# A decoder layer on one core: the attention mask moves from a VectorE addition into the score matmuls' bank

## The chip, the core and the metric

The kernel runs on one core of one Trainium2 chip. The metric is the device time of one execution in microseconds (us). TensorE is called PE here (PEld is its weight load), VectorE DVE, ScalarE ACT, GpSimd POOL, and SyncE SP. A bank is one of the core's eight matmul result buffers, 128 partitions by 512 float32.

## The reference, cut to what matters

Eight sequences of 128 tokens with 256 channels go through a windowed attention of 16 heads, a scan over time, and a gated feed-forward, each followed by a layer norm. The change touches the attention alone:

```
Q, K, V = (lora_proj(h, w..., A..., B..., 1/16) for each)     # h: normed x, 16 heads of 128
Q, K = rope(Q), rope(K)
valid = (j <= i) & (j >= i - 64 + 1)
mask = where(valid, 0, -inf)
attn = softmax(Q @ K^T / sqrt(128) + mask)
out = lora_proj(attn @ V, wo, ...)
```

## The kernel before, in words

The attention is cut into 32 units: a unit is one head for a group of four sequences (GB = 4, so 4 x 128 = 512 columns). Heads go in 8 pairs, and a pair has four units, c = 0 to 3 (group c // 2, head c % 2). Every engine runs the same list of slots s = 0 to 31; slot s works on unit s - 1's softmax, unit s - 2's transposed probabilities and unit s - 3's output while it projects unit s. Slots 4 to 27 are a hardware loop over pairs 1 to 6, the others are written out. Each engine's order is fixed by its own code, and semaphores join the engines; nothing is scheduled at run time.

Weights are split into a high and a low float32r part, and a product is three matmuls (lines 337 to 339). In a slot PE projects Q and K of unit s (12 matmuls of 512 columns into two banks of a ring of four), then does `scores` of unit s - 1 into `s_bank` (four float32 matmuls of 128 columns), then `turn_probs`, `out_project`, and what the slot's c adds: `lora_v` at c = 0, `values` (24 matmuls of 256 columns) at c = 1 and 3, `lora_o` and three `spline_weights` matmul pairs at c = 2, LoRA products for the next weights at c = 2 and 3, and last `probs_v`. A matmul into a ring bank waits on `blk_free` until the bank's previous user was read; the first bank of a new pair's Q was last used by the values of slot c = 3, which DVE copies out at L908 (`v_now`).

DVE does, in slot order: the cosine half of rope for Q (`cosine`, L871), `mask_scores` of unit s - 1 (L930 adds the mask, constant `cst[:, 1, :]`, to the scores and writes `prob`; L935 takes the negated row maximum `neg_max` of `prob`), the cosine for K, the two rope additions (L893, `q_t` and `k_t`), the reciprocal of the row sums (L942), and then what c adds: `w_sum` (L879), `v_now` (L908), `made` (L917, spline pieces), `ot_lo`, `fw_lo` and `lb` (all L864), `acc` (L902). ACT makes the half-swapped copies for rope (`turned`, L624 and L625), copies `pt` (L667), does the exponentials of a unit as four instructions (L645: in and out are `prob`, with a row sum), and the high parts (L630, L655, L661, L673). POOL multiplies by the sine (L1271), normalises `prob` (L1281) and makes some low parts (L1277).

`s_bank` may be written anew once `masked` says that L930 has read it.

Of the kernel before, what the change touches and what calls it, by code (L numbers as in the profile page):

```python
# [21 lines left out]
F32R = mybir.dt.float32r  # L22
I32 = mybir.dt.int32
ALU = mybir.AluOpType
ACT = mybir.ActivationFunctionType
AX = mybir.AxisListType

P = 128
B, T, D = 8, 128, 256
# [6 lines left out]
GB = B // GROUPS  # L36
GT = GB * T
DC = D // P
UNITS = PAIRS * GROUPS * 2
# [5 lines left out]
LORA_SCALE = 1.0 / RANK  # L45
NO_STATE = -1e38
FORGET = -2e38
MASKED = -3e38


RING = 4
# [36 lines left out]
def wait_for(engine, sem, count):  # L88

    if isinstance(count, int) and count <= 0:  # L90
        return
    engine.wait_ge(sem, count)


def decoder_layer(nc, x, ctx_t, small, consts, lora_a, lora_b, w_qkv, w_o, knots, spline, piece, out):
    with ExitStack() as stack:
        def sb(name, shape, dt=F32):
            return stack.enter_context(nc.sbuf_tensor(name, shape, dt))

        def ps(name):  # L100
            return stack.enter_context(nc.psum_tensor(name, [P, 512], F32))

        def sem(name):
            return stack.enter_context(nc.semaphore(name))
# [7 lines left out]
        cst = sb("cst", [P, 9, P])  # L112
        sm = sb("sm", [P, 3, DC])
        phi = sb("phi", [P, 3, P], F32R)
        ident = cst[:, 0, :]
        rope_cos = [cst[:, 2, :], cst[:, 4, :]]
        rope_sin = [cst[:, 3, :], cst[:, 5, :]]
# [16 lines left out]
        prob = [sb(f"prob{n}", [P, GB, T]) for n in range(2)]  # L134
# [5 lines left out]
        neg_max = sb("neg_max", [P, GB])  # L140
# [49 lines left out]
        s_bank = ps("s_bank")  # L190
# [8 lines left out]
        got_ident, got_cst = sem("got_ident"), sem("got_cst")  # L199
# [16 lines left out]
        fw_hi_ready, fw_ready = sem("fw_hi_ready"), sem("fw_ready")  # L216

        turned_ready, q_ready, k_ready = sem("turned_ready"), sem("q_ready"), sem("k_ready")
        scores_ready, masked, max_ready, exp_ready = sem("scores_ready"), sem("masked"), sem("max_ready"), sem("exp_ready")
        inv_ready, prob_ready = sem("inv_ready"), sem("prob_ready")  # L220
        pt_full, pt_ready = sem("pt_full"), sem("pt_ready")
        ot_full, ot_hi_ready, ot_ready = sem("ot_full"), sem("ot_hi_ready"), sem("ot_ready")
# [110 lines left out]
        def _(pe):  # L333
# [72 lines left out]
            def scores(u, par):  # L406

                wait_for(pe, q_ready, u + 1)
                wait_for(pe, k_ready, u + 1)
                wait_for(pe, masked, u)  # L410
                for b in range(GB):
                    mm = pe.matmul(s_bank[:, T * b:T * b + T], q_t[par][:, b, :], k_t[par][:, b, :],  # L412
                                   start=True, stop=True)
                mm.then_inc(scores_ready, 1)

            def turn_probs(u, par):
# [67 lines left out]
            def x_to_features(g, banks, full):  # L484

                for dc in range(DC):
                    for j in range(GB):
                        b = GB * g + j
                        wait_for(pe, x_normed, b + 1)
                        mm = pe.transpose(banks[dc][:, T * j:T * j + T], acc[:, b, P * dc:P * dc + P], ident)  # L490
                    mm.then_inc(full, 1)

            pe.wait_ge(got_ident, 16)
            x_to_features(0, (ring[0], ring[3]), blk_full)
            pe.wait_ge(la_ready, 1)
            pe.wait_ge(lb_ready, 1)
# [34 lines left out]
            def y_to_tokens(g):  # L531

                wait_for(pe, y_ready, DC * (g + 1))
                if g == 0:
                    wait_for(pe, masked, UNITS)
                    wait_for(pe, ot_ready, UNITS)
                for j, bank in enumerate((s_bank, to_bank)):
                    for n in range(2):
                        b = 2 * j + n
                        for c in range(DC):  # L540
                            mm = pe.transpose(bank[:, 256 * n + P * c:256 * n + P * c + P], y_t[c][:, b, :], ident)
                    mm.then_inc(y_full, 1)
# [69 lines left out]
        def _(act):  # L612
            copy = nc.scalar.activation
# [25 lines left out]
            def exponentials(u, par):  # L639

                wait_for(act, max_ready, u + 1)

                wait_for(act, inv_ready, u)
                for b in range(GB):
                    ins = copy(prob[par][:, b, :], prob[par][:, b, :], ACT.Exp,  # L645
                               bias=neg_max[:, b:b + 1], scale=1.0, accum_out=row_sum[:, b:b + 1])
                ins.then_inc(exp_ready, 1)

# [74 lines left out]
            def sum_squares(g):  # L723
                wait_for(act, (got_x0, got_x1)[g], 16)
                for b in range(GB * g, GB * g + GB):
                    if b:
                        act.wait_ge(squared, b)
                    copy(squares[:, :], x_raw[:, b, :], ACT.Square, accum_out=sum_sq[:, b:b + 1]).then_inc(squared, 1)

            def x_high(g, banks, full, full_before, ready):  # L730
                act.wait_ge(got_small, 16)
                for dc in range(DC):
                    act.wait_ge(full, full_before + dc + 1)
                    copy(xt_hi[:, dc, GT * g:GT * g + GT], banks[dc][:, :], ACT.Copy, scale=sm[:, 0, dc:dc + 1]
                         ).then_inc(ready, 1)

            sum_squares(0)

            act.wait_ge(got_la, 48)
# [113 lines left out]
        def _(dve):  # L853
            v = nc.vector
# [11 lines left out]
            def cosine(p, c, m):  # L866
                k = (BLK_Q, BLK_K)[m][c]

                wait_for(dve, blk_mid, mid_at(p, k) + 1)
                wait_for(dve, (q_ready, k_ready)[m], 4 * p + c)  # L870
                v.tensor_tensor(straight[m][:, :, :], ring[k % RING][:, :].rearrange("p (b t) -> p b t", b=GB),  # L871
                                rope_cos[m].unsqueeze(1).to_broadcast([P, GB, T]), ALU.mult).then_inc(blk_free, 1)
# [49 lines left out]
                dst, src = weight_views(w, p, 1)  # L922
                low(dst, src, weight_views(w, p, 0)[0]).then_inc(fw_ready, 1)

            def mask_scores(u, par):


                wait_for(dve, scores_ready, u + 1)
                wait_for(dve, pt_full, u - 1)
                v.tensor_tensor(prob[par][:, :, :], s_bank[:, :].rearrange("p (b t) -> p b t", b=GB),  # L930
                                cst[:, 1, :].unsqueeze(1).to_broadcast([P, GB, T]), ALU.add).then_inc(masked, 1)
                wait_for(dve, masked, u + 1)

                wait_for(dve, exp_ready, u)
                v.tensor_reduce(neg_max[:, :], prob[par][:, :, :], AX.X, ALU.max, negate=True  # L935
                                ).then_inc(max_ready, 1)

            def invert_sums(u):
# [9 lines left out]
            def slot(s, p, c):  # L948
                static = isinstance(s, int)
                active = not static or s < UNITS  # L950
                last = static and s == UNITS - 1
                if active:
                    cosine(p, c, 0)
                if not static or 0 <= s - 1 < UNITS:
                    mask_scores(s - 1, (c + 1) % 2)
                if active:
                    cosine(p, c, 1)
                    add_rotated(s, p, c, 0, q_ready)
                    add_rotated(s, p, c, 1, k_ready)
                if not static or 0 <= s - 1 < UNITS:  # L960
                    invert_sums(s - 1)
                if last:
                    low_out(s - 2)
                if active:
                    if c == 0:
                        sum_weights(4 * p + 2, 0, BLK_LV, block_at(p, BLK_LV), w_raw[:, 2, :], got_w, 16 * (p + 1))
                    if c in (1, 3):
                        new_values(p, c // 2, 0)
                        new_values(p, c // 2, 1)
                    if c == 2:  # L970
                        sum_weights(4 * p + 3, 1, BLK_LWO, block_at(p, BLK_LWO), wo_raw[:, :], got_wo, 16 * (p + 1))
                    if c == 1:
                        lora_low(p + 1)
                    if c == 2:
                        for w in range(3):
                            second_piece(p, w)
                    if c == 3 and (not static or p + 1 < PAIRS):
                        sum_weights(4 * p + 5, 1, BLK_LQK1, block_at(p, BLK_LQK1), w_raw[:, 1, :], got_w, 16 * (p + 2))
                if c == 0 and (not static or s >= 4):

                    add_to_acc(s - 3, p - 1, 0)
                if (not static or 0 <= s - 2) and not last:
                    low_out(s - 2)
                if active and c == 2 and (not static or p + 1 < PAIRS):
                    sum_weights(4 * p + 4, 0, BLK_LQK0, block_at(p, BLK_LQK0), w_raw[:, 0, :], got_w, 16 * (p + 2))
                if c == 2 and (not static or s >= 4):

                    add_to_acc(s - 3, p - 1, 1)
                if active and c == 2:
                    for w in range(3):  # L990
                        low_spline(p, w)
# [198 lines left out]
                                       ).then_inc(down_added, 1)  # L1190
                dve.wait_ge(down_added, 2 * g + j + 1)

            mask_scores(UNITS - 1, 1)

            add_to_acc(UNITS - 3, PAIRS - 1, 0)
            dve.wait_ge(acc_added, 1 + 4 * (PAIRS - 1) + 2)
# [287 lines left out]
def constant_tables(phi):  # L1484
# [12 lines left out]
    i, j = np.arange(T)[:, None], np.arange(T)[None, :]  # L1497
    consts[:, 1] = np.where((j <= i) & (j >= i - WINDOW + 1), 0.0, MASKED)
    for w in range(3):
# [70 lines left out]
```

## Time and profile before

| | |
|---|---|
| time, three runs | 455.12, 455.82, 456.26 us (median 455.82) |
| profiled execution: span from its first to its last instruction | 451.3 us |
| its own time around that span | not listed apart; the median is 4.5 us above the span |
| busy: PE, DVE, ACT, POOL | 82%, 84%, 58%, 54% |
| mean granted TensorE clock | 0.940 |

How to read it: a busy share is an average over a start, the attention's slots (the last scores are at 317.4 us), the time scan and the feed-forward. Matmuls overlap in the pipe, so a row's duration is longer than the step from its start to the next one's start. The start-to-start step is what a matmul costs in a dense stretch. "[2.22 <-DVE v_now L908]" says that the engine stood idle for 2.22 us before this instruction, and what ended that.

### The profile page before, as it was taken

What the parts mean: (1) busy time and instruction counts of PE and PEld (TensorE: products, weight loads), DVE (VectorE), ACT (ScalarE), POOL (GpSimd) and SP (SyncE); (2) the same over time, 40 slices, a digit from 0 to 9 for tenths busy, and PEclk for the clock granted to TensorE, in tenths of its full rate; (3) what the DMA queues carried; (4) which work ended last, traced back from release to release, by engine and by line L of the source; (5) the groups of instructions that cost most, each with busy time, mean ns of one, the idle gap of its engine ahead of it and who ended that gap; (6) DMA issues with size and microseconds to landing.
All of it is one profiled execution on the core that took longest, in us unless ns stands there. A gap on an engine that the chain in (4) does not pass through costs nothing. (4 is left out here: it accounts for less than half of the span.)

```text
span 451.3 us, 7985 instructions
## 1 busy us (share of the span) xinstructions
PE 372.2 (82%) x2384; PEld 333.3 (74%) x2384; DVE 380.1 (84%) x588; ACT 260.4 (58%) x637; POOL 245.6 (54%) x202
## 2 busy tenths in 40 slices
PE   0786999989989989998998997999720298969993
PEld 0574999969979878997997987898620286858883
DVE  1679899979989996998997899999799999985534
ACT  4565777667858756766884875678243075212220
POOL 2365667547647645754763764585235429941422
PEclk9998999989999999999998999999985578998998
DMA  8711121102201201210210120000000000000101
GB/s 239 217 70 54 36 71 54 37 0 96 61 0 70 76 12 39 83 35 0 96 61 0 70 68 19 1 1 1 1 0 0 0 1 1 0 1 0 48 0 47
DMA packets 9794, 18.81 MB, mean 42 GB/s; under 512 B 1648, under 2 KB 5616, under 8 KB 9776
## 3 DMA queue, kind: packets, MB, share of 16 engines
q1 hardware_dynamic: 9344, 18.00, 12.8%
q10 hardware_dynamic: 432, 0.59, 0.4%
q8 instruction: 9, 0.15, 0.1%
q14 instruction: 9, 0.07, 0.1%
HBM read 17.53 MB, written 1.05 MB: 41 GB/s over the span
## 5 line engine op out<-in xcount | busy, mean ns | idle before, releaser
L1271 POOL TENSOR_TENSOR turned<-turned,cst 128x512 f32<-128x512 f32 x64 | 85.5, 1351 | 18.2 <-ACT turned L625 17.7
L645 ACT ACTIVATE prob<-prob,neg_max 128x128 f32<-128x128 f32 x128 | 49.8, 391 | 38.4 <-DVE neg_max L935 38.4
L1281 POOL TENSOR_TENSOR prob<-prob,row_inv 128x512 f32<-128x512 f32 x32 | 33.3, 1042 | 66.7 <-DVE row_inv L942 66.7
L337 PE MATMUL ring<-xt_hi,wqk_hi 128*128 128x512 f32 x128 | 55.7, 435 | 15.5 <-DVE v_now L908 13.3
L871 DVE TENSOR_TENSOR straight<-ring,cst 128x512 f32<-128x512 f32 x64 | 43.7, 682 | 16.1 <-ACT turned L625 16.1
L338 PE MATMUL ring<-xt_lo,wqk_hi 128*128 128x512 f32 x128 | 53.0, 414 | 0.0
L339 PE MATMUL ring<-xt_hi,wqk_lo 128*128 128x512 f32 x128 | 52.6, 411 | 0.0
L624 ACT ACTIVATE turned<-ring 64x512 f32<-64x512 f32 x64 | 38.1, 595 | 14.1 <-PE ring L339 12.3
L337 PEld LDWEIGHTS ring<-xt_hi,wqk_hi 128*128 128x128 f32 x128 | 25.6, 200 | 22.0 <-DVE v_now L908 12.0
L337 PE MATMUL wo_bank<-wo_hi,ot_hi 128*128 128x256 f32 x128 | 38.8, 303 | 3.3 <-DVE ot_lo L864 3.3
L625 ACT ACTIVATE turned<-ring 64x512 f32<-64x512 f32 x64 | 37.8, 590 | 0.7
L337 PE MATMUL ring<-wv_hi,xt_hi 128*128 128x256 f32 x128 | 35.9, 281 | 1.4 <-POOL wv_lo L1277 1.4
L430 PE MATMUL to_bank<-pt,v_now 128*128 128x128 f32 x256 | 35.2, 281 | 1.5 <-ACT pt L667 1.5
L339 PE MATMUL wo_bank<-wo_hi,ot_lo 128*128 128x256 f32 x128 | 36.1, 282 | 0.0
L338 PE MATMUL wo_bank<-wo_lo,ot_hi 128*128 128x256 f32 x128 | 36.1, 282 | 0.0
L412 PEld LDWEIGHTS s_bank<-k_t,q_t 128*128 128x128 f32 x256 | 33.3, 191 | 3.6 <-issue 1.0
L339 PE MATMUL ring<-wv_hi,xt_lo 128*128 128x256 f32 x128 | 35.8, 280 | 0.0
L338 PE MATMUL ring<-wv_lo,xt_hi 128*128 128x256 f32 x128 | 35.7, 279 | 0.0
L430 PEld LDWEIGHTS to_bank<-pt,v_now 128*128 128x128 f32 x256 | 32.7, 196 | 2.8 <-ACT pt L667 2.0
L1277 POOL TENSOR_TENSOR wqk_lo<-w_sum,wqk_hi 128x512 fp32r<-128x512 f32 x15 | 19.4, 1294 | 27.2 <-ACT wqk_hi L630 21.2
L412 PE MATMUL s_bank<-k_t,q_t 128*128 128x128 f32 x256 | 33.8, 275 | 0.1
L825 ACT ACTIVATE v_now<-ring 128x512 f32<-128x512 f32 x16 | 9.6, 598 | 38.8 <-PE ring L339 38.8
(170 smaller groups left out, 1156.6 us busy)
## 6 DMA issues: line engine op xcount, KB each, us to landing
w_raw<-in_w_qkv_dram SPq DMA_DIRECT2D x8, 768.0 KB, 4.1
lb_raw<-in_lora_b_dram SPq DMA_DIRECT2D x27, 96.0 KB, 2.1
wo_raw<-in_w_o_dram SPq DMA_DIRECT2D x8, 256.0 KB, 2.6
spline_tab<-in_spline_dram SPq DMA_DIRECT2D x24, 64.0 KB, 1.8
x_raw<-in_x_dram SPq DMA_DIRECT2D x2, 512.0 KB, 7.1
second<-in_piece_dram SPq DMA_DIRECT2D x8, 128.0 KB, 2.1
v_t<-in_ctx_t_dram SPq DMA_DIRECT2D x1, 1024.0 KB, 11.9
knot_rows<-in_knots_dram SPq DMA_DIRECT2D x8, 96.0 KB, 1.9
```

Source lines behind the costliest of these rows:

```text
L337: pe.matmul(dst, lh, rh, start=first, stop=False, skip_group_check=True)
L338: pe.matmul(dst, lh, rl, start=False, stop=False, skip_group_check=True)
L339: return pe.matmul(dst, ll, rh, start=False, stop=last, skip_group_check=True)
L412: mm = pe.matmul(s_bank[:, T * b:T * b + T], q_t[par][:, b, :], k_t[par][:, b, :], start=True, stop=True)
L430: mm = pe.matmul(to_bank[:, T * b:T * b + T], v_now[g][:, b, DH * hh:DH * hh + DH], pt[:, b, :], start=True, stop=True)
L624: copy(flat[0:64, :], bank[64:128, :], ACT.Copy)
L625: copy(flat[64:128, :], bank[0:64, :], ACT.Copy).then_inc(blk_mid, 1)
L645: ins = copy(prob[par][:, b, :], prob[par][:, b, :], ACT.Exp, bias=neg_max[:, b:b + 1], scale=1.0, accum_out=row_sum[:, b:b + 1])
L871: v.tensor_tensor(straight[m][:, :, :], ring[k % RING][:, :].rearrange("p (b t) -> p b t", b=GB), rope_cos[m].unsqueeze(1).to_broadcast([P ...
L1271: gp.tensor_tensor(turned[m][:, :, :], turned[m][:, :, :], rope_sin[m].unsqueeze(1).to_broadcast([P, GB, T]), ALU.mult).then_inc(turned_re ...
L1277: gp.tensor_tensor(dst, w_sum[:, parity, :], high.bitcast(F32), ALU.subtract).then_inc(w_ready, 1)
L1281: gp.tensor_tensor(prob[par][:, :, :], prob[par][:, :, :], row_inv[:, :].unsqueeze(2).to_broadcast([P, GB, T]), ALU.mult).then_inc(prob_re ...
```

## The change

A copy of the identity and the mask is kept as float32r (`unit_mask`), made once by ACT at the start. In `scores`, PE first multiplies the identity with the mask, repeated four times over the 512 columns, which overwrites `s_bank` with the mask; the four score matmuls then accumulate on it. DVE's addition is gone, the maximum reads `s_bank` and the exponentials read `s_bank` too and write `prob`. PE therefore waits for the last exponentials (`exp_ready`) before it writes `s_bank`, and the exponentials take over the wait for `pt_full`, which protects `prob`. The masked value becomes -(2^127).

```
-MASKED = -3e38
+MASKED = -(2.0 ** 127)
...
+        unit_mask = sb("unit_mask", [P, 2, P], F32R)
...
                 wait_for(pe, q_ready, u + 1)
                 wait_for(pe, k_ready, u + 1)
-                wait_for(pe, masked, u)
+                wait_for(pe, exp_ready, u)
+                pe.matmul(s_bank[:, :], unit_mask[:, 0, :], unit_mask[:, 1, :].unsqueeze(1).to_broadcast([P, GB, T]),
+                          start=True, stop=False, skip_group_check=True)
                 for b in range(GB):
                     mm = pe.matmul(s_bank[:, T * b:T * b + T], q_t[par][:, b, :], k_t[par][:, b, :],
-                                   start=True, stop=True)
+                                   start=False, stop=True, skip_group_check=True)
...
             pe.wait_ge(got_ident, 16)
+            pe.wait_ge(mask_cast, 1)
...
                 wait_for(act, inv_ready, u)
+
+                wait_for(act, pt_full, u - 1)
                 for b in range(GB):
-                    ins = copy(prob[par][:, b, :], prob[par][:, b, :], ACT.Exp,
+                    ins = copy(prob[par][:, b, :], s_bank[:, T * b:T * b + T], ACT.Exp,
                                bias=neg_max[:, b:b + 1], scale=1.0, accum_out=row_sum[:, b:b + 1])
...
+            act.wait_ge(got_ident, 16)
+            copy(unit_mask[:, :, :], cst[:, 0:2, :], ACT.Copy).then_inc(mask_cast, 1)
             sum_squares(0)
...
-            def mask_scores(u, par):
+            def max_scores(u):
                 wait_for(dve, scores_ready, u + 1)
-                wait_for(dve, pt_full, u - 1)
-                v.tensor_tensor(prob[par][:, :, :], s_bank[:, :].rearrange("p (b t) -> p b t", b=GB),
-                                cst[:, 1, :].unsqueeze(1).to_broadcast([P, GB, T]), ALU.add).then_inc(masked, 1)
-                wait_for(dve, masked, u + 1)
                 wait_for(dve, exp_ready, u)
-                v.tensor_reduce(neg_max[:, :], prob[par][:, :, :], AX.X, ALU.max, negate=True
+                v.tensor_reduce(neg_max[:, :], s_bank[:, :].rearrange("p (b t) -> p b t", b=GB), AX.X, ALU.max, negate=True
```

PE at the scores of the loop's slot c = 0, before (the last projection of K, then the scores):

```order
L338 MATMUL ring<-xt_lo,wqk_hi 128x512
L339 MATMUL ring<-xt_hi,wqk_lo 128x512
L92 REGISTER_ALU [waits k_ready,q_ready]
L412 MATMUL s_bank<-k_t,q_t 128x128 [waits masked]
L412 MATMUL s_bank<-k_t,q_t 128x128 x3
L92 REGISTER_ALU [waits prob_ready]
L421 MATMUL to_bank<-cst,prob 128x128 [waits ot_ready]
```

One matmul of 512 columns comes in ahead of the four, and the wait is for the exponentials. The same place in the changed kernel (its lines 340 and 341 are 338 and 339 of before, 416 is 412):

```order
L340 MATMUL ring<-xt_lo,wqk_hi 128x512
L341 MATMUL ring<-xt_hi,wqk_lo 128x512
L92 REGISTER_ALU [waits k_ready,q_ready]
L413 MATMUL s_bank<-unit_mask 128x512 [waits exp_ready]
L416 MATMUL s_bank<-k_t,q_t 128x128 x4
L92 REGISTER_ALU [waits prob_ready]
L425 MATMUL to_bank<-cst,prob 128x128 [waits ot_ready]
```

Nothing else moves on PE: this stands in each of the 32 units. On DVE, from the last spline low part of slot c = 2 through the softmax of slot c = 3 to the copies `v_now`, before:

```order
L864 TENSOR_TENSOR fw_lo<-made,fw_hi 128x8x32
L92 REGISTER_ALU
L871 TENSOR_TENSOR straight<-ring,cst 128x512
L930 TENSOR_TENSOR prob<-s_bank,cst 128x512
L935 TENSOR_REDUCE neg_max<-prob 128x4
L92 REGISTER_ALU
L871 TENSOR_TENSOR straight<-ring,cst 128x512
```

What follows is the same both times: the cosine for K, the two rope additions, the reciprocal, `v_now`. The changed kernel at this place (880, 940 and 873 are 871, 935 and 864 of before):

```order
L873 TENSOR_TENSOR fw_lo<-made,fw_hi 128x8x32
L92 REGISTER_ALU
L880 TENSOR_TENSOR straight<-ring,cst 128x512
L940 TENSOR_REDUCE neg_max<-s_bank 128x4
L92 REGISTER_ALU
L880 TENSOR_TENSOR straight<-ring,cst 128x512
```

The addition alone is gone, and the maximum has another source.

## Rows read from the trace of the kernel before

**Rows 1.** The page, part 1 (engine, busy, share) and part 2 (40 slices, tenths).

```profile
PE 372.2 (82%) x2384; PEld 333.3 (74%) x2384; DVE 380.1 (84%) x588; ACT 260.4 (58%) x637; POOL 245.6 (54%) x202
...
PEclk9998999989999999999998999999985578998998
```

**Rows 2.** Waits, whole span: who waited for whom, us in total, times, longest.

```profile
PE ring L337 <- DVE v_now L908: 13.3, 6, 2.3
...
PE ring L368 <- DVE lb L864: 3.8, 1, 3.8
...
ACT squares L728 <- DMA x_raw<-in_x_dram: 3.3, 1, 3.3
```

**Rows 3.** Timeline of PE over slots c = 2 and 3 (start us, us).

```profile
223.01 0.40 PE L337 MATMUL ring<-xt_hi,wqk_hi 128*128 128x512 f32 x1
223.24 0.39 PE L338 MATMUL ring<-xt_lo,wqk_hi 128*128 128x512 f32 x1
...
230.22 0.40 PE L403 MATMUL ring<-coef_lo,phi 96*128 96x512 f32 x1
...
243.09 0.80 PE L337 MATMUL ring<-xt_hi,wqk_hi 128*128 128x512 f32 x1 [2.22 <-DVE v_now L908]
```

**Rows 4.** Timeline of DVE in the same stretch.

```profile
231.61 0.46 DVE L917 COPY_PREDICATED made<-second,ring 128x256 f32<-128x256 int32 x1 [0.52 <-ACT made L655]
...
234.35 4.26 DVE L864 TENSOR_TENSOR fw_lo<-made,fw_hi 128x256 f32 x3
...
239.14 0.67 DVE L930 TENSOR_TENSOR prob<-s_bank,cst 128x512 f32<-128x512 f32 x1
239.84 0.69 DVE L935 TENSOR_REDUCE neg_max<-prob 128x4 f32<-128x512 f32 x1
...
242.24 0.17 DVE L942 RECIPROCAL row_inv<-row_sum 128x4 f32<-128x4 f32 x1
242.34 1.29 DVE L908 COPY v_now<-ring 128x512 f32<-128x512 f32 x2
```

**Rows 5.** Busy in slot c = 0 after two of six stalls; the clock follows the engines.

```profile
92.64:100.91 8.27, 8.27 (x46) 7.31 (x47) 4.94 (x9) 4.69 (x12) 4.32 (x4) 0.79 0.00 0
131.04:137.75 6.71, 6.71 (x47) 6.17 (x47) 4.93 (x9) 4.70 (x12) 4.24 (x4) 1.00 0.00 0
```

**Rows 6.** Timeline of ACT before the third spline piece.

```profile
230.52 0.63 ACT L630 ACTIVATE wo_hi<-w_sum 128x512 fp32r<-128x512 f32 x1 [0.50 <-DVE w_sum L879]
231.06 0.37 ACT L655 ACTIVATE made<-ring 128x256 f32<-128x256 f32 x1
```

**Rows 7.** Groups by line and shape: count, busy us, mean ns of one.

```profile
L871 DVE TENSOR_TENSOR straight<-ring,cst 128x512 f32<-128x512 f32 x64 | 43.7, 682 | 16.1 <-ACT turned L625 16.1
...
L935 DVE TENSOR_REDUCE neg_max<-prob 128x4 f32<-128x512 f32 x32 | 22.0, 686 | 1.6
...
L667 ACT ACTIVATE pt<-to_bank 128x512 f32<-128x512 f32 x32 | 19.2, 600 | 7.4 <-PE to_bank L421 6.9
...
L630 ACT ACTIVATE wqk_hi<-w_sum 128x512 fp32r<-128x512 f32 x16 | 10.1, 631 | 12.2 <-DVE w_sum L879 11.4
```

**Rows 8.** Timeline of PE at two other pauses, in slot 29 and the feed-forward.

```profile
293.14 0.63 PE L421 MATMUL to_bank<-cst,prob 128*128 128x128 f32 x4 [0.94 <-DVE ot_lo L864]
...
397.27 0.33 PE L541 MATMUL s_bank<-cst,k_t 128*128 128x128 f32 x1 [1.84 <-DVE straight L1137]
```

**Rows 9.** Timeline of PE and DVE where the attention ends.

```profile
318.87 0.28 PE L339 MATMUL wo_bank<-wo_hi,ot_lo 128*128 128x256 f32 x1
...
319.19 1.29 DVE L902 TENSOR_TENSOR acc<-wo_bank,acc 128x512 f32<-128x512 f32 x2
```

**Rows 10.** DMA of the first 20 us: KB, us from issue to landing.

```profile
cst<-in_consts_dram ACTq DMA_DIRECT2D x1, 128.0 KB, 3.1
```

**Rows 11.** Timeline: DVE's low parts in slot 2; POOL's start in the loop's c = 2.

```profile
48.03 1.28 DVE L864 TENSOR_TENSOR fw_lo<-made,fw_hi 128x256 fp32r<-128x256 f32 x3
...
234.03 1.27 POOL L1277 TENSOR_TENSOR wqk_lo<-w_sum,wqk_hi 128x512 fp32r<-128x512 f32 x1 [1.49 <-ACT wqk_hi L630]
```

More of the change, by code:

```diff
@@ L218, in decoder_layer @@
         turned_ready, q_ready, k_ready = sem("turned_ready"), sem("q_ready"), sem("k_ready")
-        scores_ready, masked, max_ready, exp_ready = sem("scores_ready"), sem("masked"), sem("max_ready"), sem("exp_ready")
+        scores_ready, max_ready, exp_ready = sem("scores_ready"), sem("max_ready"), sem("exp_ready")
+        mask_cast = sem("mask_cast")
         inv_ready, prob_ready = sem("inv_ready"), sem("prob_ready")
@@ L534, in y_to_tokens @@
                 if g == 0:
-                    wait_for(pe, masked, UNITS)
+                    wait_for(pe, exp_ready, UNITS)
                     wait_for(pe, ot_ready, UNITS)
@@ L954, in slot @@
                 if not static or 0 <= s - 1 < UNITS:
-                    mask_scores(s - 1, (c + 1) % 2)
+                    max_scores(s - 1)
                 if active:
@@ L1191, in add_down @@
                 dve.wait_ge(down_added, 2 * g + j + 1)
-            mask_scores(UNITS - 1, 1)
+            max_scores(UNITS - 1)
             add_to_acc(UNITS - 3, PAIRS - 1, 0)
```

## The prediction

> **What bounds the kernel now.** The page comes first: PE and DVE are both above 80% busy, so shares alone don't say which of them the removed addition (DVE) or the added matmul (PE) is paid on [rows 1]. The waits do. In the attention PE stands idle for one thing that recurs: L337, a new pair's first projection, waits for `v_now` L908, 13.3 us in 6 waits of up to 2.3 [rows 2]. Apart from those six, PE runs dense from slot 2 to slot 28, so there a matmul added to PE costs its full step.
>
> The timelines show why PE waits. In slot c = 2 the DVE runs into a wait for ACT's `made` and starts the third piece at 231.61; from there it never pauses until `v_now` at 242.34, with `fw_lo` (4.26), the mask addition at 239.14, the maximum at 239.84 and the reciprocal at 242.24 in between [rows 4]. PE restarts at 243.09 after 2.22 us of idle [rows 3]. So the stall's end is set by DVE's chain, and one of the four additions of a pair, the one of slot c = 3, lies in it. The other three lie before the wait for `made`.
>
> The stalls have a second price. After the first, slot c = 0 takes 8.27 us at a mean granted clock of 0.79; after the second 6.71 us at 1.00 [rows 5]. PE ran dense before both stalls. The six take turns (the other four repeat these two rows): three are followed by a stretch at 1.2 GHz, three are not. One such stretch costs 8.27 - 6.71 = 1.56 us.
>
> **The change part by part.**
>
> *The mask matmul.* No row has it, but it has the shape of L337 to L339 (float32r, 512 columns), whose starts are 0.23 apart, 223.01 to 223.24, though each row lasts 0.40 [rows 3]. I take 0.23, since its neighbours on both sides are matmuls and it overlaps with them; the other bound is 0.40. There are 32.
>
> *The addition.* The maximum started 239.84 - 239.14 = 0.70 after the addition and can now start in its place, as slot c = 3's scores are done by then. That is 0.70 per unit of DVE time.
>
> *The maximum from the bank.* L935 takes 686 ns from SBUF; L871, as many elements read from a bank, 682 [rows 7]. So I take no difference; the other bound is that the new maximum and its exponentials use up the 0.70 again. The Trainium skill, "VectorE: DVE Perf Modes", section on the TRN2 errata, gives a DVE instruction a fixed cost of 58 cycles from SBUF and 120 from PSUM at 0.96 GHz, which speaks against this step. By it each maximum would be 62 / 0.96 = 65 ns longer, an estimate from that page, and the sum 0.4 us higher over the six stalls. The rows show no such difference, and the sum goes by them.
>
> *The exponentials from the bank.* ACT's copy of 512 elements takes 600 ns from a bank (L667) and 631 from SBUF (L630) [rows 7], so four of them gain 0 to 0.1 us. I take 0: the reciprocal behind them stands on DVE behind the K rope addition, which is done at about the same time. Their new wait for `pt_full` is for transposes two units old and costs nothing.
>
> *PE's new wait, `exp_ready` in place of `masked`.* It would hold up everything behind the scores on PE. In the latest case, c = 3, the exponentials end just before the reciprocal at 242.24, and PE's next scores come after 243.09 plus a slot's twelve projections of 0.23, at 245.9. Nothing waits.
>
> *The start.* ACT's new copy needs `cst`, which lands 3.1 us after its issue as ACT's first transfer [rows 10]; ACT then still waits for `x_raw`, 3.3 us in all [rows 2]. The copy (about 0.5 us) lies in that wait: 0. Without the cover it would be 0.5 us.
>
> *The stall.* The chain from the wait for `made` gets 0.70 shorter. Does the wait itself move? Before, ACT made the third piece at 231.06 because it stood behind `wo_hi` at 230.52, which waited for DVE's `w_sum` [rows 6]; that comes earlier now, as the addition of slot c = 2 is gone ahead of it. Then PE's spline matmul sets it: it ends at 230.22 + 0.40 = 230.62, with the mask matmul of slot 2 at 230.85, and ACT could start about 0.05 to 0.1 later, near 230.92. That is 0.14 earlier than 231.06. So, from slot 2's start, `v_now` comes 0.84 earlier and PE arrives 2 x 0.23 = 0.47 later (mask matmuls of slots 2 and 3; unrounded 0.233). The stall falls from 2.22 to 2.22 - 0.84 - 0.47 = 0.91.
>
> *The sum.* From slot to slot:
> - Start to first stall: PE is held once by `lb` in slot 2, for 3.8 us [rows 2], which hides the mask matmul there. Those of slots 3 to 7 lie behind it: five, +1.17. The first stall gives back 1.31: -0.14.
> - Five pairs from stall to stall: four mask matmuls, +0.93, against -1.31: -0.38 each, -1.9 together.
> - The clock: pauses of 0.94 and 1.84 us elsewhere [rows 8] were followed by no stretch at 1.2 GHz, so a pause of 0.91 should not be either: -3 x 1.56 = -4.7.
> - Behind the last stall: five mask matmuls, +1.17; slot 29's wait of 0.94 [rows 8] goes, since it is for DVE's `ot_lo`, behind slot 28's addition: +0.2.
> - The last unit: the addition's 0.70 buys nothing, since DVE's `acc` at 319.19 waits for PE's matmul that starts at 318.87 and lasts 0.28 [rows 9]: 0. What comes behind, scan and feed-forward, is unchanged.
>
> Together -0.14 - 1.9 - 4.7 + 0.2 = -6.5: the span goes from 451.3 to 444.8, and the median, which lies 4.5 above the span, from 455.82 to 449.3. Two thirds of the gain are clock, not DVE time.
>
> **The rivals.**
>
> *The clock keeps falling* (0.12). If where a pause lies matters more than its length, three of the shorter pauses can still draw it. For: equal stalls of 2.2 did and did not. Against: the 1.84 pause that didn't. The sum without the clock's term is -1.8: 454.0.
>
> *It falls at all six stalls: slower* (0.07). The pairs get shorter, and nothing in the rows says that the pauses keep taking turns. Each added stretch is +1.56, so six make -1.8 + 4.7 = +2.9: 458.7. It decides from the fifth on: with four it would be -0.3, no change (0.06), 455.5. The Trainium skill, "TensorE: Matmul & The Clock Gate", on HAM oscillation, describes a kernel whose TensorE clock is throttled anew at every wait between its groups of matmuls, which speaks for this rival. The trace agrees for three of its six stalls only.
>
> *The bank is slower to read* (0.10). If the maximum and the exponentials from the bank use up the 0.70, the stall is 2.22 - 0.14 - 0.47 = 1.61, below 1.84, so the clock still stays up. Each stall then gives 0.61, and the sum is 1.17 - 0.61 + 5 x (0.93 - 0.61) + 0.2 - 4.7 = -2.3: 453.5. Against it are the 682 and 686 ns.
>
> *The low parts slip ahead of POOL: much faster* (0.07). `fw_lo` x3 takes 4.26 in the loop and 1.28 in slot 2 [rows 4, 11], where DVE starts it before POOL's `wqk_lo`; in the loop it starts 0.32 after POOL does, at 234.35 against 234.03. Had DVE's chain moved ahead by that much, the stall would be gone altogether: six times 0.91 more, 443.8. Against: both sides hang on the same ACT instructions behind 231.06, so they move together.
>
> **How the numbers follow.** Forecast 449.3 with 0.58; its own range, from a mask matmul up to 0.1 us dearer and a chain off by 0.3 per stall, and one clock stretch more or less in the feed-forward, is 447 to 451.5. The cases add up: 0.58 + 0.12 + 0.07 + 0.06 + 0.10 + 0.07 = 1. To hold 8 in 10 the range must take in the slow bank and the lasting clock: 446.0 to 454.6. About 0.3%, 1.4 us, is what a measurement here tells from no change. Faster are the forecast, the slow bank, the low parts' case and most of the lasting clock (454.0 is 0.4% below): 0.83. The same: 0.10. Slower: 0.07.
>
> **What would show it.** In the changed profile: mask matmuls in 0.23 steps before the scores, no L930, six PE waits for `v_now` of 0.9 instead of 2.2, a granted clock of 1.00 in every slot c = 0 of the loop, `fw_lo` still 4.3, the maximum at 0.69. It is wrong if the pauses stay near 2 us, if a slot c = 0 runs below full clock, or if PE waits ahead of the mask matmul.

## The result, and the profile of the changed kernel

The changed kernel takes 443.44 us, the median of four runs (443.13 to 445.4); before took 455.76 beside it (455.12 to 456.26). The ratio is 0.9751, with a 95% interval of 0.9726 to 0.9777: 2.5% faster. That is 5.9 us below the forecast and 2.6 below the lower end of its range. The profiled execution took 443.55 us, with a span of 441.8 and a mean granted clock of 0.953.

The page of the changed kernel, parts 1 and 2, against [rows 1]:

```profile
PE 372.0 (84%) x2416; PEld 335.8 (76%) x2416; DVE 365.2 (83%) x556; ACT 257.2 (58%) x638; POOL 244.8 (55%) x202
...
PEclk9999999999999999999999999999885588999998
```

PE has 32 more matmuls and DVE 32 fewer instructions. PE's busy time did not rise all the same (372.2 to 372.0). One reason stands in the clock row: the dips in the attention have gone, so its matmuls take less time. A second, waits that were counted as busy, is shown further down.

The waits of the changed kernel over the whole span (us in total, times, longest), against [rows 2]:

```profile
DVE made L926 <- ACT made L662: 6.9, 8, 0.9
...
DVE neg_max L940 <- PE s_bank L416: 6.4, 17, 0.4
...
PE ring L339 <- DVE v_now L917: 5.8, 6, 1.0
```

There are still six waits of PE for `v_now`, now 5.8 us together where they were 13.3. DVE, with less to do, waits more itself: for ACT's `made` (6.9 us for 4.0 before), and for the scores (6.4 for 2.6).

The timeline of PE over slots c = 2 and 3 of the changed kernel (start us, us), against [rows 3]:

```profile
188.98 0.56 PE L354 MATMUL ring<-lb,la 96*128 96x128 f32 x4
189.37 0.44 PE L339 MATMUL ring<-xt_hi,wqk_hi 128*128 128x512 f32 x1
...
191.99 0.40 PE L341 MATMUL ring<-xt_hi,wqk_lo 128*128 128x512 f32 x1
192.22 0.40 PE L413 MATMUL s_bank<-unit_mask 128*128 128x512 f32 x1
192.45 1.05 PE L416 MATMUL s_bank<-k_t,q_t 128*128 128x128 f32 x8
...
200.46 0.50 PE L339 MATMUL ring<-xt_hi,wqk_hi 128*128 128x512 f32 x1 [0.95 <-DVE v_now L917]
```

And the timeline of DVE in the same stretch, against [rows 4]:

```profile
189.74 0.45 DVE L926 COPY_PREDICATED made<-second,ring 128x256 f32<-128x256 int32 x1 [0.84 <-ACT made L662]
...
192.49 4.26 DVE L873 TENSOR_TENSOR fw_lo<-made,fw_hi 128x256 f32 x3
196.67 0.67 DVE L880 TENSOR_TENSOR straight<-ring,cst 128x512 f32<-128x512 f32 x1
197.27 0.67 DVE L940 TENSOR_REDUCE neg_max<-s_bank 128x4 f32<-128x512 f32 x1
...
199.75 1.25 DVE L917 COPY v_now<-ring 128x512 f32<-128x512 f32 x2
```

Slot c = 3 begins at 189.37; the row ahead of it is taken up below. The mask matmul starts 0.23 after the last projection and the scores 0.23 after it. The maximum follows the cosine directly. From the third piece to `v_now` DVE needs 199.75 - 189.74 = 10.01 us, where it needed 10.73. PE's pause is 0.95, where it was 2.22.

The windows over slot c = 0 behind the first, the fourth and the last of the six pauses (length, then PE, PEld, DVE, ACT, POOL busy, and the clock), against [rows 5]:

```profile
91.56:98.51 6.95, 6.95 (x47) 6.36 (x48) 5.06 (x9) 5.00 (x14) 4.27 (x4) 1.00 0.00 0
...
200.46:207.39 6.93, 6.93 (x47) 6.34 (x48) 5.04 (x9) 5.00 (x14) 4.26 (x4) 1.00 0.00 0
...
273.16:280.09 6.93, 6.93 (x48) 6.33 (x48) 6.72 (x18) 4.24 (x10) 4.56 (x4) 1.00 0.01 2
```

All six, these and the three between them, last 6.93 to 6.95 us at 1.00. None is at 1.2 GHz.

The groups by line and shape (count, busy us, mean ns of one), against [rows 7]:

```profile
L652 ACT ACTIVATE prob<-s_bank,neg_max 128x128 f32<-128x128 f32 x128 | 45.2, 370 | 21.9 <-DVE neg_max L940 21.8
...
L940 DVE TENSOR_REDUCE neg_max<-s_bank 128x4 f32<-128x512 f32 x32 | 21.9, 683 | 6.4 <-PE s_bank L416 6.4
```

The maximum from the bank takes 683 ns, from SBUF it took 686. The Trainium skill, "VectorE: DVE Perf Modes", TRN2 errata, would have made it 65 ns longer, an estimate from that page; the trace disagrees, and the measurement decides.

**Where the spans part.** By PE's slots, the profiled executions compare as follows.

| stretch | before | after | difference | forecast |
|---|---|---|---|---|
| start to the end of the first pause | 92.64 | 91.56 | -1.08 | -0.14 |
| first to last pause's end | 188.92 | 181.60 | -7.32 | -6.6 |
| from there to the end | 169.7 | 168.6 | -1.1 | +0.2 |
| span | 451.3 | 441.8 | -9.5 | -6.5 |

The median fell by 12.3. The 2.8 that the spans don't show are the base's, as the first experiment tells.

### The profile page after: what moved, and what is told of

The parts are those of the page before. It is cut to its first block and busy times, and to the rows that moved or that the text cites. A ratio compares the mean times of both kernels' runs of the same rounds, so it can differ in the third digit from the quotient of the medians.

```text
span 441.8 us, 7994 instructions
## 1 busy us (share of the span) xinstructions
PE 372.0 (84%) x2416; PEld 335.8 (76%) x2416; DVE 365.2 (83%) x556; ACT 257.2 (58%) x638; POOL 244.8 (55%) x202
## 3 DMA queue, kind: packets, MB, share of 16 engines
q1 hardware_dynamic: 9344, 18.00, 13.3%
HBM read 17.53 MB, written 1.05 MB: 42 GB/s over the span
## 5 line engine op out<-in xcount | busy, mean ns | idle before, releaser
L339 PE MATMUL ring<-xt_hi,wqk_hi 128*128 128x512 f32 x128 | 53.8, 420 | 7.7 <-DVE v_now L917 5.8
L652 ACT ACTIVATE prob<-s_bank,neg_max 128x128 f32<-128x128 f32 x128 | 45.2, 370 | 21.9 <-DVE neg_max L940 21.8
L340 PE MATMUL ring<-xt_lo,wqk_hi 128*128 128x512 f32 x128 | 51.3, 401 | 0.0
L341 PE MATMUL ring<-xt_hi,wqk_lo 128*128 128x512 f32 x128 | 51.1, 399 | 0.0
L339 PEld LDWEIGHTS ring<-xt_hi,wqk_hi 128*128 128x128 f32 x128 | 24.6, 193 | 13.5 <-DVE v_now L917 5.7
```

What stands on the lines that cost most here:

```text
L339: pe.matmul(dst, lh, rh, start=first, stop=False, skip_group_check=True)
L340: pe.matmul(dst, lh, rl, start=False, stop=False, skip_group_check=True)
L341: return pe.matmul(dst, ll, rh, start=False, stop=last, skip_group_check=True)
L652: ins = copy(prob[par][:, b, :], s_bank[:, T * b:T * b + T], ACT.Exp, bias=neg_max[:, b:b + 1], scale=1.0, accum_out=row_sum[:, b:b + 1])
```

## The experiments

In the expectations, theory A is the prediction's mechanism: DVE's chain ends the pause, long pauses draw the clock down, and the profiled execution of before was a quick one. The rivals are stated with each. Ratios are to the kernel before, run beside each group: medians 455.15 us for the first four, 455.31 for the next four, 454.41 for the last two.

**1. before_again: nothing is edited.** It asks what lies between span and time, and how often the clock falls.

> The kernel before, unchanged, so that each of its executions shows its span and granted clock. Theory A (the profiled execution of before was a quick one): time and span differ by about 1.8 us as they do in the changed kernel, so executions of 455.8 us have spans near 454, at a granted clock below 0.940, because they hold more stretches at 1.2 GHz than the three of the profiled one. Theory B (the change took time out of what lies around the span): the spans are 451.3 at 0.940, and time minus span is 4.5 us.

Measured: 455.07 us (453.58 to 455.75), ratio 1.0008 (0.9987 to 1.003). Its profiled execution took 455.57 us with a span of 453.6: 2.0 between them. In all further runs of before the two are 2.0 to 2.1 apart, and in four of the changed kernel 1.8. So the given profile, 451.3, belongs to an execution of about 453.3, not of 455.82. Its windows over slots c = 0 behind the first three pauses, columns as above:

```profile
93.69:101.94 8.25, 8.25 (x46) 7.30 (x47) 4.93 (x9) 4.69 (x12) 4.32 (x4) 0.79 0.00 0
132.09:140.33 8.24, 8.24 (x46) 7.34 (x47) 4.94 (x9) 4.69 (x12) 4.30 (x4) 0.79 0.00 0
170.47:177.19 6.72, 6.72 (x47) 6.18 (x47) 4.95 (x9) 4.71 (x12) 4.23 (x4) 1.00 0.00 0
```

The fourth and the sixth were at 1.2 GHz too: four of six, with other pauses than in the given profile, and two in a row. They don't take turns. The stretch behind the sixth pause cost nothing in the end: slots 28 to 30 take 25.76 us with it and 25.79 in the given profile without it, because slot 29 then takes 9.26 for 10.40, without its wait of 0.94 [rows 8], and slot 30 8.40 for 8.70. First to last pause it takes 188.86 us (given profile: 188.92); the 2.3 more of span lie ahead of the first pause (+1.05) and behind the last (+1.28).

**2. mask_matmul_alone: before with the mask matmul added.** The scores overwrite it, and DVE's addition stays; `unit_mask` is made as in the changed kernel.

```
+                pe.matmul(s_bank[:, :], unit_mask[:, 0, :], unit_mask[:, 1, :].unsqueeze(1).to_broadcast([P, GB, T]),
+                          start=True, stop=True, skip_group_check=True)
                 for b in range(GB):
```

> Before, with the mask matmul put in front of the scores, which overwrite it; the addition on DVE stays. Theory A (a step of 0.234 us, and the clock falls by the length of a pause): the six pauses of PE fall from 2.2 to 1.75 us, below the 1.84 that drew no stretch at 1.2 GHz, so the clock stays at 1.00 in slot c = 0. The mask matmuls cost about +3.7 us, the clock gives back 4.7 to 7.5: 452 to 455. Rival (the clock falls at these pauses whatever their length): 459 to 460. Rival (a mask matmul costs its row's 0.40): one more microsecond per pair than either.

Measured: 455.58 us (453.25 to 456.57), ratio 1.0013 (0.9991 to 1.0035): the same as before. Its waits, and its windows over slot c = 0 behind the first two pauses:

```profile
PE ring L339 <- DVE v_now L915: 11.8, 6, 2.0
```

```profile
92.65:101.04 8.39, 8.39 (x48) 7.45 (x48) 4.93 (x9) 4.68 (x12) 4.30 (x4) 0.81 0.00 0
131.42:138.38 6.96, 6.96 (x48) 6.37 (x48) 4.95 (x9) 4.70 (x12) 4.24 (x4) 1.00 0.00 0
```

The pause shrank to 1.96, not to 1.75, since the mask matmul of slot c = 2 made that slot only 0.04 longer (8.78 for 8.74): it lies in a wait that PE had there already. Only this first one of the six stretches was at 1.2 GHz. A pair at full clock takes 37.33 us, 0.49 more than before's 36.84. So 32 more matmuls cost about what the clock gives back; the expected 452 to 455 was just missed. The profile is that of the fastest of ten executions, at a mean granted clock of 0.943 where the others have 0.935 to 0.939, so the others may hold more stretches at 1.2 GHz than this one shows.

**3. addition_off_alone: after without the mask matmul.** The scores aren't masked, so every token attends to all others.

```
-                pe.matmul(s_bank[:, :], unit_mask[:, 0, :], unit_mask[:, 1, :].unsqueeze(1).to_broadcast([P, GB, T]),
-                          start=True, stop=False, skip_group_check=True)
...
-                                   start=False, stop=True, skip_group_check=True)
+                                   start=True, stop=True)
```

> The changed kernel without the mask matmul: scores are not masked, which leaves out the causal window of the attention. DVE and ACT do what they do in the changed kernel. Theory A: the pauses are 0.95 + 2 x 0.234 = 1.4 us, no stretch at 1.2 GHz, and a pair is 0.47 shorter than in the changed kernel: 0.7 before the first stall, 5 x 0.47 between stalls, 1.2 behind: 443.4 - 4.2 = 439.2. Rival (the mask matmul is hidden everywhere): 443.4. Rival (pauses of 1.4 draw the clock down again): 444 to 449.

Measured: 441.11 us (439.02 to 442.21), ratio 0.969 (0.9639 to 0.9741). A pair takes 35.63 us, 0.67 less than after's 36.30. Slots c = 0, 1 and 2 are 0.22 to 0.23 shorter each; in c = 3 PE's shorter work only lengthens the pause. Its waits:

```profile
PE ring L339 <- DVE v_now L915: 7.1, 6, 1.3
```

The pause is 1.17, not the expected 1.4: without the mask matmul of slot c = 2, PE's spline matmul ends earlier, ACT's `made` with it, and DVE's chain starts 0.22 earlier. So with the additions gone the chain that ends the pause begins on PE, and a mask matmul ahead of it is paid whole. None of the six stretches was at 1.2 GHz. The time is 1.9 above the expected 439.2: from first to last pause the profile takes 178.22 us, 3.4 less than after, but 0.4 more ahead of the first pause and 1.5 more behind the last.

**4. pause_filled: before, with one slot's products repeated.** In slot c = 3, PE computes the probabilities times V three times, into the same place.

```
-                for b in range(GB):
+                for b in [*range(GB)] * (3 if fill else 1):
```

> Before, with the four matmuls of probs_v done three times over in slots c = 3 (the same values each time): PE's own pause before a new pair is filled by 1.6 of its 2.2 us, and nothing else changes; masks, additions and stall ends stay where they were. Theory A (the pauses draw the clock down): no stretch at 1.2 GHz in the loop, and the time falls by 4.7 to 7.5 us less 1.6 for slot 3, where there is no pause: 449.9 to 452.7. Rival (the slow stretches have nothing to do with the pauses): 455.8 to 457.4, with clock 0.79 in some slots c = 0.

Measured: 451.0 us (450.09 to 451.75), ratio 0.9917 (0.989 to 0.9944): faster with more work. Its waits, and its windows behind the first and the last pause:

```profile
PE ring L337 <- DVE v_now L908: 2.7, 6, 0.5
```

```profile
95.52:102.23 6.71, 6.71 (x47) 6.17 (x47) 4.93 (x9) 4.89 (x13) 4.22 (x4) 1.00 0.00 0
...
279.85:286.53 6.68, 6.68 (x47) 6.14 (x47) 6.43 (x17) 3.71 (x7) 4.50 (x4) 1.00 0.00 0
```

All six slots c = 0 are at full clock. Slot 3 has no pause to fill and grew from 9.68 to 11.46; without that +1.78 the gain is 4.15 + 1.78 = 5.9 us, or 3.8 stretches of 1.56. This measures the clock's price by itself: the pause of 2.2 us draws it down, and with all but 0.4 of it filled by work of no use the clock stayed up.

**5. addition_back_c3 and 6. addition_back_c2: after, with DVE's addition done again in one slot of four.** Its output isn't read; with c = 2 in place of 3 it is the other kernel.

```
+                if par is not None:
+                    wait_for(dve, pt_full, u - 1)
+                    v.tensor_tensor(prob[par][:, :, :], s_bank[:, :].rearrange("p (b t) -> p b t", b=GB),
+                                    cst[:, 1, :].unsqueeze(1).to_broadcast([P, GB, T]), ALU.add)
...
-                    max_scores(s - 1)
+                    max_scores(s - 1, (c + 1) % 2 if c == 3 else None)
```

> The changed kernel with DVE's addition put back in slots c = 3 alone (its result is overwritten by the exponentials). Theory A (the addition of c = 3 lies in the chain that ends PE's pause): the pauses grow from 0.95 by 0.70 to 1.65 us, too short to draw the clock down each time: 6 x 0.70 = 4.2 more than the changed kernel's 443.4, 447.6, and up to 3 us more if some still draw it. Rival (DVE is the bound everywhere, so any addition costs its 0.70): the same here, so the run with c = 2 decides.

> The same with the addition put back in slots c = 2 alone, seven of them on the path at most. Theory A (it lies before the wait for made, and counts only through DVE's w_sum, for which PE waits a little in slot c = 2, and through made): 0.15 to 0.3 per pair, 444.5 to 445.5, slots c = 2 longer by 0.1 to 0.2, pauses at about 1.0 to 1.1. Rival (DVE is the bound): 447.6, with pauses of 1.65.

Measured with c = 3: 449.13 us (446.04 to 452.42), ratio 0.9857 (0.9789 to 0.9925). The pause is 1.54 and a pair 36.90, 0.60 longer; it is 0.60 and not 0.70 because here the maximum doesn't read what the addition writes, and starts 0.60 after it. The windows of its slots c = 0 behind the last two pauses, of 1.54 and 1.64:

```profile
241.04:247.97 6.93, 6.93 (x47) 6.35 (x48) 5.05 (x9) 4.99 (x14) 4.26 (x4) 1.00 0.00 0
278.02:286.49 8.47, 8.47 (x47) 7.46 (x48) 7.14 (x21) 4.99 (x14) 4.25 (x4) 0.80 0.00 0
```

Only the last was at 1.2 GHz. Measured with c = 2: 446.6 us (444.37 to 448.24), ratio 0.9797 (0.9763 to 0.9831). Its waits read as after's do:

```profile
PE ring L339 <- DVE v_now L917: 5.8, 6, 1.0
```

From first to last pause it takes 181.59 us, after 181.60. So of the four additions of a pair only that of c = 3 was on the path, as the prediction had it; that of c = 2 lies ahead of DVE's wait for `made` and costs nothing, less than the 0.15 to 0.3 that I expected. Its median alone, 446.6, is nearer to the rival's 447.6 than to the theory's range, but the rival's pauses of 1.65 aren't there. Its profiled execution, the slowest of the four, has its additional time outside the loop: 2.4 us ahead of the first pause, with a stretch at 1.2 GHz in 42.5 to 49.3 where after has one in 42.0 to 45.4, and 2.2 behind the last pause. Why the other three are above after's median isn't shown.

**7. low_parts_later and 8. before_low_parts_later: DVE's three `fw_lo` move from slot c = 2 to the end of c = 3,** behind `v_now`, in after and in before.

```
-                if active and c == 2:
+                if active and c == 3:
                     for w in range(3):
                         low_spline(p, w)
```

> The changed kernel with DVE's three fw_lo moved from the end of slot c = 2 to the end of slot c = 3, behind v_now. Theory A (they are what makes v_now late): the six pauses of 0.95 go, 443.4 - 5.7 = 437.7. Rival (the wait moves: fw_lo now delays the cosine of slot c = 0 and PE waits there for a ring bank or for k_t): 442 to 445.

> The kernel before with the same move of fw_lo. Theory A: the pauses of 2.2 us go without touching the mask, and the stretches at 1.2 GHz with them: 455.2 - 6 x 2.2 - 4 x 1.56 = 435.7, and since PE is then dense the mask matmul would only cost: the changed kernel with the same move is slower by up to 2 us. Rival (DVE's addition then bounds the loop): 439 to 443, so that the mask matmul pays even without the pause.

Measured: 443.12 us (442.29 to 444.46), ratio 0.9731 (0.9708 to 0.9754), and 450.47 (450.11 to 452.0), ratio 0.9906 (0.9881 to 0.9932). In the first the pauses of the loop went, and a pair takes 35.09; but PE now waits in slots 5 and 29, where DVE has long work just ahead (the doubling into `acc`, the scan's tables). Its timeline of PE there:

```profile
70.34 0.63 PE L425 MATMUL to_bank<-cst,prob 128*128 128x128 f32 x4 [1.37 <-DVE ot_lo L873]
...
284.02 0.63 PE L425 MATMUL to_bank<-cst,prob 128*128 128x128 f32 x4 [1.28 <-DVE ot_lo L873]
```

Those two slots, 11.57 and 12.65 for 9.49 each, take back 5.2 us. In the second, DVE has the additions as well and the wait moves into every pair:

```profile
PE to_bank L421 <- DVE ot_lo L864: 8.7, 7, 1.7
```

Two of these waits, of 1.74 and 1.57 in slots 5 and 29, each with another of 1.3 to 1.4 shortly before it, have a stretch at 1.2 GHz right behind them. Both expectations of the theory (437.7 and 435.7) failed: the stall was not removed but handed to the next thing that DVE delivers late. The first result lies in its rival's range (442 to 445); the second, 450.47, lies above its rival's too (439 to 443).

**9. after_moved and 10. before_moved: the same move except in pair 0, and the scan's tables made before slot 3,** in after and in before.

```
-                if active and c == 2:
+                if active and c == (2 if static and p == 0 else 3):
...
             slot(2, 0, 2)
-            slot(3, 0, 3)
...
+            dve.wait_ge(la_ready, 1)
             dve.wait_ge(decay_exp, 1)
...
+            slot(3, 0, 3)
```

> The changed kernel with fw_lo moved behind v_now in slots c = 3 of all pairs but the first, and DVE's scan tables moved from slot 28 to slot 3, where DVE waits. Theory A (the move alone lost in slots 5 and 29 what it won in the loop, because DVE had other long work in slots 4 and 28): pairs stay at 35.1 us, slots 5 and 29 fall from 11.6 and 12.7 to about 9.5 each, so the time is some 5 below that run's 443.1 and 1 less for its long first slots: 436 to 438. Rival (the waits move once more, to another part of slots 28 to 31): 440 to 443.

> The kernel before with the same two moves. Theory A (DVE bounds the loop once the pause is gone, as the pairs of 35.75 against 35.09 us show): some 0.66 a pair and a few shorter waits behind the loop more than the changed kernel with these moves, 6 to 8 us: 443 to 445. Rival (with the pause gone PE is dense and the mask matmul only costs): 434 to 436, below the changed kernel with these moves.

Measured: 440.04 us (438.18 to 440.63), ratio 0.9669 (0.9626 to 0.9712), and 445.51 (443.34 to 445.89), ratio 0.9787 (0.9741 to 0.9833). The window over one pair of each:

```profile
93.95:129.04 35.09, 35.09 (x250) 32.48 (x248) 31.69 (x48) 25.93 (x68) 22.91 (x18) 1.00 0.15 51
```

```profile
94.53:130.28 35.75, 34.67 (x246) 31.75 (x244) 33.06 (x53) 26.54 (x68) 22.94 (x18) 1.00 0.15 50
```

In the first PE is busy for the whole pair. In the second it has 35.75 - 34.67 = 1.08 us of wait in each, for DVE's `ot_lo`, more than the 35.09 - 34.67 = 0.42 that PE's work is shorter. So the change pays with the loop's pauses for `v_now` gone too: of the 5.5 us between the two, the six pairs' 0.66 make 4.0. One pause for `v_now` is left in each, ahead of slot 4: 2.18 in the second, with a stretch at 1.2 GHz behind it (slot 4 takes 8.26 us there, its like 6.70), and 1.15 in the first, with none. The first is the fastest version here and beats both kernels (its interval lies below that of the changed kernel, 0.9726 to 0.9777); slot 3 is 1.5 us longer than after's for the moved tables. Both expectations of the theory were missed, 436 to 438 by 2.0 and 443 to 445 by 0.5. The first time lies in the rival's range, 440 to 443, but not for its reason: no wait moved to slots 28 to 30, which take 6.92, 9.50 and 8.39 as in after.

## Why the prediction was wrong

The direction and the mechanism held, and the time fell below the range. None of the rivals came true: the measured 443.44 is close to the 443.8 of the low parts' rival, but by chance, since `fw_lo` still takes 4.26 us and the pauses are still there. Point by point:

- *Mask matmul, 0.23 each.* Right: 0.23. But the prediction's "there a matmul added to PE costs its full step" fails in slot c = 2: it went from 8.74 to 8.79 us.
- *Addition, 0.70 of DVE time, of which only that of c = 3 counts.* Right (experiments 5 and 6).
- *Maximum no dearer from the bank.* Right, 683 and 686 ns. *Exponentials 0:* the four of a unit got 0.15 us shorter (1.41 for 1.56) and it bought nothing, as the reciprocal stands behind other DVE work.
- *No wait of PE for `exp_ready`, none at the start.* Right; the trace has no wait of PE ahead of the mask matmul.
- *`v_now` 0.84 earlier, pause 0.91.* The pause is 0.95, but by two errors that cancel: `v_now` came 0.99 earlier and PE 0.28 later instead of 0.47.
- *Clock, -3 x 1.56.* Right for the given execution: six of six at 1.00. As support I had that a pause of 1.84 drew none. That was too weak a bound, since one of 1.64 and one of six of 1.96 did; pauses of 0.95 drew none in the two kernels that have them. The given trace spoke against the bound already: in the feed-forward PE waits 1.99 us until 375.34 and 1.96 until 406.02, and the 4.3 us from there on have a mean clock of 0.60 and 0.61. The slow bank's rival leaned on the same bound at 1.61.

Two steps failed. The first is the base: "the median, which lies 4.5 above the span". It took the distance of one profiled execution to the median of others as constant. Time and span of one and the same execution lie 2.0 apart in before and 1.8 in after. From the sum's own 444.8, the time would have been 444.8 + 1.8 = 446.6, inside the range: 2.7 of the 5.9 us.

The second is the sum, 3.0 us short. It took PE as dense wherever its rows leave no gap ("Apart from those six, PE runs dense from slot 2 to slot 28") and so charged every mask matmul in full: the pairs' "-0.38 each" and, behind the last stall, "+0.2" gave too small a gain. PE isn't dense there. Rows of matmuls overlap (0.40 long at a step of 0.23), so a short wait lies under the row before it. In a pair at full clock c = 2's steps show it. The timeline of PE before slot c = 3, in the kernel before:

```profile
230.46 0.66 PE L352 MATMUL ring<-lb,la 96*128 96x128 f32 x4
230.96 0.45 PE L337 MATMUL ring<-xt_hi,wqk_hi 128*128 128x512 f32 x1
```

The four matmuls step 0.50 here and 0.39 in the changed kernel (188.98 to 189.37, above), with no gap noted at either. The view of waits of before had the cause, in PEld's rows, not in PE's:

```profile
PEld ring L352 <- DVE w_sum L879: 2.5, 7, 0.8
```

The slots of a pair at full clock, with the mask matmul and the additions each there or not, show what ends this wait (us):

| kernel | additions | mask matmul | c = 0 | c = 1 | c = 2 | c = 3 with its pause | pause |
|---|---|---|---|---|---|---|---|
| before | yes | no | 6.71 | 9.26 | 8.74 | 12.13 | 2.2 |
| mask_matmul_alone | yes | yes | 6.95 | 9.50 | 8.78 | 12.10 | 1.96 |
| addition_off_alone | no | no | 6.72 | 9.26 | 8.57 | 11.08 | 1.17 |
| after | no | yes | 6.94 | 9.50 | 8.79 | 11.08 | 0.95 |

In slots c = 0 and c = 1 the mask matmul costs its 0.23 either way. In c = 2 it costs 0.05 with the additions, since it takes up time in which PE waited for `w_sum`, and 0.22 without them, when that wait is gone; taking the additions out shortens c = 2 by 0.17 where there is no mask matmul and by nothing where there is one. Of the 0.19 that c = 2 got cheaper than forecast, 0.11 is in the step above; the rest is spread over smaller steps. So, its pause aside, a pair got 0.74 longer, not 0.93, and the period fell 0.54 (36.84 to 36.30), not 0.38: five times 0.16 is 0.8, the loop's -0.7.

The same shows ahead of the loop's first stall. Slots 3 to 7 went from 46.78 to 46.22, -0.56 where -0.14 was forecast, as slot 5 got only 0.04 longer and slot 6 0.06 shorter with their mask matmuls. Behind the last pause slots 28 to 30 fell by 0.98 where 0.24 was forecast (three mask matmuls against the wait of 0.94): slot 29 took 9.49 for 10.39, where its noted wait and about 0.2 more went against a mask matmul, and slot 30 took 8.39 for 8.70. In slot 30 two steps shrank, the scores' (1.04 to 0.89) and that from the last spline matmuls to the next slot (0.91 to 0.55). Before the latter the timeline of before notes a wait of 0.20 for DVE's `made`, and that of the changed kernel none.

That is 0.4, 0.7 and 0.7 of the 3.0. The other 1.1 stay open: 0.5 lies ahead of slot 3, where two executions of before differ by 1.0 themselves, and 0.6 behind slot 30, where they differ by 1.3 and the clock's low stretches fall differently in each execution.

## What to carry to other kernels

Add a sum over a profiled execution to that execution's own time, not to the median of others; a second profile of the same kernel shows how much its span moves by itself. Before costing an instruction on an engine that looks dense, compare its steps with those of the same work elsewhere in the program, and look at the weight load's waits as well: work put into a hidden wait is nearly free as long as that wait is there, and costs its full step once another change has taken the wait away. A pause in dense TensorE work can have a price beyond its length, so price a change by the pauses that it leaves, then by its busy time.

## What the runs showed of the hardware

- The length of PE's pause between dense slots against the stretches at 1.2 GHz right behind it (each about 1.5 us longer), over the six of each profile: 2.2 us, 3 and 4 of 6 (before, twice); 1.96, 1 of 6; 1.54, 0 of 5, and 1.64, the one; 1.17, 0.95 (twice) and 0.43, none. Length alone doesn't decide it: where the attention ends, a wait of PE of 1.49 us for `ot_lo` was followed by such a stretch in after_moved (mean clock 0.55 in 310.16 to 313.90), and the same wait of 1.49 us was not in addition_back_c3 (1.00 in 320.35 to 324.10). The Trainium skill, "TensorE: Matmul & The Clock Gate", on HAM oscillation, describes a kernel whose clock is throttled anew at every wait between its groups of matmuls, waits for DMA of some 3 to 5 us. The pauses listed here are shorter, and even at 2.2 us the clock fell only part of the time.
- Filling the pauses of 2.2 us down to 0.43 with useless matmuls made the kernel 0.8% faster (0.9917).
- An exponential of 128 x 128 takes 370 ns from a bank and 391 from SBUF, while the maximum takes 683 and 686.
- DVE's three low parts still take 4.26 us beside POOL's `wqk_lo` in the changed loop, as in [rows 4], against 1.28 in slot 2 of the kernel before [rows 11].
